# Routing steps of a mixture of experts put between the steps of the attention before it, with a row buffer of their own

### Which function is being tuned?

```python
x = x + mla_attention(rmsnorm(x, norm1_w), ...)      # 16 heads of 8 channels
x = x + moe(rmsnorm(x, norm2_w), ...)

def moe(x, gate_w, gate_b, W1, b1, W2, b2):
    top = jnp.argmax(x @ gate_w.T + gate_b, axis=-1)
    onehot = jax.nn.one_hot(top, 4)
    h = jax.nn.relu(einsum('btd,ehd->bteh', x, W1) + b1)     # 512 hidden
    y = einsum('bteh,edh->bted', h, W2) + b2
    return einsum('bted,bte->btd', y, onehot)
```

### What does the change do?

The routing steps of the eight units get times of their own in the attention's schedule of steps (0 is the start of slot 16, where the last batch is in its second slot): unit u begins at 5 + 5u, or when the second of its two batches has its residual added if that is later. They are issued between the attention's steps from there on, and what is left follows the attention. The row buffer leaves PR for a tile of its own with four units' or eight tiles' rows; tile loads are issued four tiles ahead instead of two, and wait for the tile eight before. T, gate and rank share PSUM bank 6.

```diff
-        ROWS = PR[:, :, :].rearrange("p a t -> p (a t)")[:, 0:8 * RW]
-        SRC = ROWS.rearrange("p (m t c) -> p m t c", m=2, t=4)
-        IN = ROWS.rearrange("p (r t c) -> p r t c", r=4, t=2)
+        row_tile = sb("row_tile", [P, 16 * RW])
+        ROWS, ROWS_U = row_tile[:, :], row_tile[:, :].bitcast(U32)
+        SRC = ROWS.rearrange("p (m t c) -> p m t c", m=4, t=4)
+        IN = ROWS.rearrange("p (r t c) -> p r t c", r=8, t=2)
...
+        ROUTE_FIRST, ROUTE_UNIT = 5, 5
+        RESID_AT = next(at for at, _, step, _ in STEPS["M"] if step == "project") + 0.5
+        def attention(eng, part, layer, route_part=None):
+            routes = [] if layer == 0 else route_steps()
...
-                for step, b, u in attention_slot(at):
+                for tau, _, step, b, u in attention_slot(at):
+                    while it is None and routes and routes[0][0] <= tau + (c - NB) * UNITS:
+                        _, unit, route_step = routes.pop(0)
+                        route_part(eng, route_step, batch(layer - 1, None, unit, 2, NU))
                     part(eng, "A" if b.layer == 0 else "M", step, b, u)
...
         def dve_e_stats(dve, b):
+            dve.wait_ge(S["resid_added"], (b.layer + 1) * NB + 2 * b.x + 2)
...
         def pe_e_T(pe, b):
             pe.wait_ge(S["e_normed"], b.n * 4 + 4)
-            wait(pe, S["e_hT"], b.n)
+            if b.x == 0:
+                pe.wait_ge(S["v_copied"], (b.layer + 2) * NB)
+            wait(pe, S["r_place"], b.n * 3)
...
         def sp_t_load(sp, f, j):
-            wait(sp, t_sent[n % 4], n // 4 * 32)
+            wait(sp, t_sent[n % 4], (n // 4 - 1) * 32)
...
-        ROUTE_ORDER = (("norm", 1), ("T", 1), ("hT", 1), ("route", 2), ("rank", 2), ("gate", 1), ("stats", 0), ("rstd", 0),
-                       ("sums", 2), ("place", 2), ("src", 1), ("send", 2))
-        TILE_ORDER = (("load", -2), ("weights", -1), ("hid", 0), ("relu", 0), ("T", -1), ("hT", -1), ("y", 1), ("out", 1),
+        ROUTE_AT = {"stats": 0, "rstd": 0, "src": 1, "norm": 2, "T": 2, "hT": 2, "gate": 3.5, "route": 3.5, "sums": 3.5,
+                    "rank": 5, "place": 5, "send": 5}
+        def route_steps():
+            steps = []
+            for u in range(NU):
+                begin = max(ROUTE_FIRST + ROUTE_UNIT * u, RESID_AT + UNITS * (2 * u + 1 - NB))
+                steps += [(begin + at, u, step) for step, at in ROUTE_AT.items()]
+            return sorted(steps, key=lambda e: e[:2])
+        TILE_ORDER = (("load", -4), ("weights", -1), ("hid", 0), ("relu", 0), ("T", -1), ("hT", -1), ("y", 1), ("out", 1),
...
-        def experts(eng, part, f):
+        def experts(eng, part, f, steps):
-            for k in range(NU + 2):
-                for step, d in ROUTE_ORDER:
-                    if 0 <= k - d < NU:
-                        route_part(eng, step, batch(f, None, k - d, 2, NU))
+            for _, u, step in steps:
+                route_part(eng, step, batch(f, None, u, 2, NU))
+            eng.wait_ge(S["resid_added"], (f + 2) * NB)
             counts(eng, f)
-            for k in range(-2, NTILE + 1):
+            for k in range(-4, NTILE + 1):
```

More of the change, by code:

```diff
@@ L253, in program @@
         RES = k32[2][:, 2 * DH:].rearrange("p (r t c) -> p r t c", r=4, t=2)
-        ROWS = PR[:, :, :].rearrange("p a t -> p (a t)")[:, 0:8 * RW]
-        SRC = ROWS.rearrange("p (m t c) -> p m t c", m=2, t=4)
-        SRC_ID = ROWS.bitcast(U32).rearrange("p (m t c) -> p m t c", m=2, t=4)
-        IN = ROWS.rearrange("p (r t c) -> p r t c", r=4, t=2)
-        IN_ID = ROWS.bitcast(U32).rearrange("p (r t c) -> p r t c", r=4, t=2)
+        row_tile = sb("row_tile", [P, 16 * RW])
+        ROWS, ROWS_U = row_tile[:, :], row_tile[:, :].bitcast(U32)
+        SRC = ROWS.rearrange("p (m t c) -> p m t c", m=4, t=4)
+        SRC_ID = ROWS_U.rearrange("p (m t c) -> p m t c", m=4, t=4)
+        IN = ROWS.rearrange("p (r t c) -> p r t c", r=8, t=2)
+        IN_ID = ROWS_U.rearrange("p (r t c) -> p r t c", r=8, t=2)
         OHS = sb("OHS", [P, 2, 16])
@@ L261, in program @@
         place = sb("place", [P, 20])
-        place_u = sb("place_u", [P, 2, 4], U32)
+        place_u = sb("place_u", [P, 4, 4], U32)
         tab = sb("tab", [P, 5, NE])
@@ L295, in program @@
         maxrow_landed = [sem(f"maxrow_landed{i}") for i in range(3)]
-        r_sent = [sem(f"r_sent{i}") for i in range(2)]
-        t_in = [sem(f"t_in{i}") for i in range(4)]
+        r_sent = [sem(f"r_sent{i}") for i in range(4)]
+        t_in = [sem(f"t_in{i}") for i in range(8)]
         t_sent = [sem(f"t_sent{i}") for i in range(4)]
@@ L922, in attention_slot @@
             order.sort(key=lambda e: e[:2])
-            return [e[2:] for e in order]
-        def attention(eng, part, layer):
+            return order
+        ROUTE_FIRST, ROUTE_UNIT = 5, 5
+        RESID_AT = next(at for at, _, step, _ in STEPS["M"] if step == "project") + 0.5
+        def attention(eng, part, layer, route_part=None):
+            routes = [] if layer == 0 else route_steps()
             def slot(it, c):
@@ L949, in attention @@
                 slot(None, c)
+            return routes
         def dve_part(dve, kind, step, b, u):
@@ L1050, in program @@
         TABLE_STEPS = 17
-        HID_BANKS, T_BANKS, Y_BANKS, RANK_BANK = ((0, 1), (2, 5)), (6, 7), (3, 4), 5
+        HID_BANKS, T_BANKS, Y_BANKS, RANK_BANK = ((0, 1), (2, 5)), (6, 7), (3, 4), 6
         def e_cols(b, t=None):
@@ L1068, in pool_e_rstd @@
             pool.wait_ge(S["e_moments"], v + 4)
+            if b.x == 0:
+                pool.wait_ge(S["x_normed"], NB * 2 + (b.layer + 1) * NB * 4)
             wait(pool, S["e_normed"], v)
@@ L1083, in dve_e_norm @@
             dve.wait_ge(S["e_rstd"], b.n * 4 + 4)
-            wait(dve, r_sent[b.m], b.use * 64)
+            wait(dve, r_sent[b.n % 4], b.n // 4 * 64)
             for t in range(4):
-                dve.tensor_scalar(SRC[:, b.m, t, 0:C], X1[:, e_cols(b, t)], rs[:, 3, t:t + 1], None,
+                dve.tensor_scalar(SRC[:, b.n % 4, t, 0:C], X1[:, e_cols(b, t)], rs[:, 3, t:t + 1], None,
                                   ALU.mult).then_inc(S["e_normed"], 1)
         def dve_e_src(dve, b):
-            dve.tensor_tensor(SRC[:, b.m, :, C:2 * C], X[:, e_cols(b)].rearrange("p (t c) -> p t c", t=4),
+            wait(dve, r_sent[b.n % 4], b.n // 4 * 64)
+            dve.tensor_tensor(SRC[:, b.n % 4, :, C:2 * C], X[:, e_cols(b)].rearrange("p (t c) -> p t c", t=4),
                               X1[:, e_cols(b)].rearrange("p (t c) -> p t c", t=4), ALU.add).then_inc(S["r_src"], 1)
-            dve.tensor_copy(SRC_ID[:, b.m, :, 2 * C], W["c_ids"][:, b.x * 4:b.x * 4 + 4]).then_inc(S["r_src"], 1)
+            dve.tensor_copy(SRC_ID[:, b.n % 4, :, 2 * C], W["c_ids"][:, b.x * 4:b.x * 4 + 4]).then_inc(S["r_src"], 1)
         def pe_e_T(pe, b):
             pe.wait_ge(S["e_normed"], b.n * 4 + 4)
-            wait(pe, S["e_hT"], b.n)
+            if b.x == 0:
+                pe.wait_ge(S["v_copied"], (b.layer + 2) * NB)
+            wait(pe, S["r_place"], b.n * 3)
             for t in range(4):
-                mm = pe.transpose(bank[6][:, t * P:(t + 1) * P], SRC[:, b.m, t, 0:C], ident[:, :])
+                mm = pe.transpose(bank[6][:, t * P:(t + 1) * P], SRC[:, b.n % 4, t, 0:C], ident[:, :])
             mm.then_inc(S["e_xT"], 1)
@@ L1109, in pe_e_gate @@
             pe.wait_ge(S["e_hT"], b.n + 1)
-            wait(pe, S["e_route"], b.n * 6)
             for t in range(4):
-                mm = pe.matmul(bank[7][:, t * NE:(t + 1) * NE], HT[:, b.m, t * P:(t + 1) * P], W["e_gate"][:, :],
+                mm = pe.matmul(bank[6][:, t * NE:(t + 1) * NE], HT[:, b.m, t * P:(t + 1) * P], W["e_gate"][:, :],
                                start=True, stop=True)
@@ L1123, in dve_e_route @@
             wait(dve, S["r_rank"], b.n)
-            dve.tensor_tensor(LG[:, :], bank[7][:, 0:16], W["rows"][:, 0:16], ALU.add).then_inc(s, 1)
+            dve.tensor_tensor(LG[:, :], bank[6][:, 0:16], W["rows"][:, 0:16], ALU.add).then_inc(s, 1)
             dve.wait_ge(s, v + 1)
@@ L1154, in pe_e_rank @@
             wait(pe, S["r_sums"], b.n * 2)
-            wait(pe, S["r_place"], b.n * 3)
-            dst, oh = bank[RANK_BANK], OH[:, b.m, :]
+            dst, oh = bank[RANK_BANK][:, 16:32], OH[:, b.m, :]
             pe.matmul(dst[:, 0:16], W["c_upto"][:, 0:P], oh, start=True, stop=False, skip_group_check=True)
@@ L1167, in dve_e_place @@
             dve.wait_ge(S["r_rank"], b.n + 1)
-            dve.tensor_tensor(place[:, 0:16], bank[RANK_BANK][:, 0:16], OH[:, b.m, :], ALU.mult).then_inc(s, 1)
+            dve.tensor_tensor(place[:, 0:16], bank[RANK_BANK][:, 16:32], OH[:, b.m, :], ALU.mult).then_inc(s, 1)
             dve.wait_ge(s, v + 1)
@@ L1171, in dve_e_place @@
             dve.wait_ge(s, v + 2)
-            dve.tensor_copy(place_u[:, b.m, :], place[:, 16:20]).then_inc(s, 1)
+            dve.tensor_copy(place_u[:, b.n % 4, :], place[:, 16:20]).then_inc(s, 1)
```

(28 more changed lines are left out.)

### What does the profiler show before the change?

The page is one execution under the profiler, slowest core; times in us unless marked ns, Lnnn a source line. Parts: engine busy times, 40 slices in busy tenths (PEclk is TensorE's granted clock), DMA queues, the critical chain, the costliest instruction groups (busy, mean ns, idle before and its releaser), DMA issues. The chain is left out here.

```text
span 1688.6 us, 36699 instructions
## 1 busy us (share of the span) xinstructions
PE 1339.4 (79%) x11318; PEld 984.0 (58%) x11318; DVE 992.8 (59%) x2725; ACT 730.4 (43%) x1638; POOL 499.5 (30%) x1023
## 2 busy tenths in 40 slices
PE   2688899999999997436875889956999999534777
PEld 1355566667777775335664667634777777433665
DVE  1665566678888883332224888846888887233122
ACT  1244455545555554003442666621555555300443
POOL 4111111123333320442332333332333331244133
PEclk7699899999999999556997999975999999755799
DMA  7443444433333221112222000002332322011221
GB/s 212 111 124 106 117 121 114 122 83 90 98 92 99 81 89 45 37 42 66 60 64 56 1 1 0 0 1 81 90 99 83 101 86 74 9 43 50 62 58 50
DMA packets 120004, 123.14 MB, mean 73 GB/s; under 512 B 44470, under 2 KB 100663, under 8 KB 119756
## 3 DMA queue, kind: packets, MB, share of 16 engines
q1 hardware_dynamic: 84796, 101.55, 21.0%
q0 software_dynamic: 5504, 12.63, 2.1%
q10 hardware_dynamic: 29584, 7.47, 2.1%
HBM read 81.58 MB, written 39.62 MB: 72 GB/s over the span
## 5 line engine op out<-in xcount | busy, mean ns | idle before, releaser
L634 ACT ACTIVATE PR<-bank 128x512 f32<-128x512 f32 x576 | 337.2, 595 | 277.4 <-PE bank L736 135.8
L458 DVE TENSOR_REDUCE NM<-bank 128x2 f32<-128x512 f32 x384 | 256.9, 685 | 57.1 <-PE bank L736 54.4
L732 PE MATMUL bank<-w_c_masks,w_c_identb 128*128 128x256 bf16 x768 | 218.7, 285 | 39.2 <-DMA k_tile<-k_dram 33.5
L461 DVE TENSOR_REDUCE NM<-bank 128x4 f32<-128x512 f32 x192 | 132.2, 689 | 67.4 <-PE bank L742 67.2
L800 PE MATMUL bank<-PR,VP 128*32 128x256 f32 (+1 forms) x3072 | 170.3, 341 | 0.0
L739 PE MATMUL bank<-w_c_masks,w_c_identb 128*128 128x512 bf16 x384 | 152.9, 398 | 11.2 <-ACT PR L634 5.4
L736 PE MATMUL bank<-k_tile,q_tile 72*128 72x256 bf16 x768 | 155.9, 286 | 0.0
L736 PE MATMUL bank<-q_tile,k_tile 75*128 75x256 bf16 x768 | 151.7, 280 | 0.0
L539 POOL TENSOR_TENSOR parts<-rest,parts 128x256 bf16<-128x256 f32 x96 | 64.5, 671 | 234.4 <-DVE parts L443 234.4
L800 PEld LDWEIGHTS bank<-PR,VP 128*32 128x32 f32 x3072 | 81.7, 111 | 76.0 <-issue 39.4
L732 PEld LDWEIGHTS bank<-w_c_masks,w_c_identb 128*128 128x128 bf16 x768 | 76.6, 100 | 77.0 <-issue 37.7
(11 more groups left out here) (226 smaller groups left out, 2829.9 us busy)
## 6 DMA issues: line engine op xcount, KB each, us to landing
q_tile<-q_dram SPq DMA_DIRECT2D x96, 288.0 KB
k_tile<-k_dram SPq DMA_DIRECT2D x288, 96.0 KB
PR<-rows_dram SPq DMA_DIRECT2D x38, 257.0 KB, 2.8
q_dram<-parts SPq DMA_DIRECT2D x144, 64.0 KB, 2.0
k_dram<-parts SPq DMA_DIRECT2D x144, 64.0 KB, 2.6
a_dram<-QKVG ACTq DMA_DIRECT2D x16, 384.0 KB, 4.6
RT<-a_dram SPq DMA_DIRECT2D x48, 128.0 KB, 2.6
w_e_w<-e_w SPq DMA_DIRECT2D x1, 2048.0 KB, 8.0
```

Of the source, the lines that this page charges most:

```text
L458: dve.tensor_reduce(NM[:, b.m, h:h + 3:2, 1], src[:, :].rearrange("p (h k) -> p h k", h=2), AX.X, ALU.max, negate=True).then_inc(S["score_ ...
L461: dve.tensor_reduce(NM[:, b.m, head(q, 0):head(q, 0) + 7:2, 0], src[:, :].rearrange("p (h k) -> p h k", h=4), AX.X, ALU.max, negate=True). ...
L634: act.activation(PR[:, u % PR_RING, :], bank[ST_BANK[u % 2]][:, :], ACT.Exp, scale=SCALE).then_inc(S["exps_done"], 1)
L732: pe.matmul(dst[:, :].rearrange("p (h t) -> p h t", h=2)[:, :, full * P:(full + 1) * P], identb[:, :], mask[:, 0:2, :], start=True, stop=F ...
```

### How long did it take before?

| | before |
|---|---|
| measured time, median of 3 runs | 1689.04 us (1674.64 to 1689.92) |
| profiled execution: time, span | 1690.37 us, 1688.6 us |
| TensorE matmul busy | 1339.4 us (79%) |
| VectorE busy | 992.8 us (59%) |
| ScalarE busy | 730.4 us (43%) |
| GpSimd busy | 499.5 us (30%) |
| mean granted TensorE clock | 0.861 |

### What was expected?

The prediction took serial routing units to hold the tail near 141 us and TensorE to set the tiles' pace. Routing gained nothing, tiles 17 us per layer, twice: 34 us, giving 1656 us, 8 times in 10 between 1618 and 1690.

### What happened to the run time?

Run time went down by 2.5%.

The changed kernel takes 1640.54 us (median of 4 runs, 1635.25 to 1647.87) beside 1681.84 us for the kernel before (4 runs): a ratio of 0.9752, 95% interval 0.9715 to 0.9789. The profiled execution took 1645.09 us, its span is 1643.3 us, its mean granted clock 0.86.

The account below looks back on a forecast made before the run.

Parts of the forecast that it names:

- both mechanisms: Routing: sends ahead of the next rstd on GpSimd make units serial; tiles: eight buffers remove loads' waits for buffer sends.
- the total of 34 us: Whole kernel: forecast gain of 17 us per layer, twice, all from the tiles.
- two terms of the sum: Tail and routing, 143 us becoming about 141, nothing gained; and the tiles, gaining 17 us per layer.
- The routing gains nothing.: Attention's tail and routing: eight serial links and the sends' landing make about 141 us where 143 stood.
- the 104 us of routing behind the attention: Between the attention's last residual and first tile load: 104 us of routing and table with nothing beside them.
- The size of the link: Routing chain from one unit to the next: 15 us, or 17 with attention steps queued between.
- the forecast's term, by which 143 us of tail and routing become 141: Tail and routing: 39 + 104 = 143 us before; eight links with the sends' landing make about 141.
- The tiles gain 17 us per layer, at near 5 us a tile.: Tile stage: load waits removed, TensorE sets the pace, near 5 us a tile instead of 6; 17 us per layer.
- Loads four tiles ahead.: Tile stage: together with eight buffers, loads four tiles ahead remove about 22 us of load waits after the first tile.
- The opposite outcome: Clock stays low in the tail: links 20 us, each layer loses 20, tiles return 5, about 1719 us; slower 0.08.

### Why was the prediction right?

The main cause of the 41 us: a tile load no longer waits for the send of the tile four before it. With eight tile slots in a memory of their own, and everything else as in the kernel before, the kernel took 1624.89 us, a ratio of 0.9639 against 0.9752 for the whole change, and each layer's tiles 82 us instead of 114 to 116. The other half of the change, the routing between the attention's steps, took some of that back: with it alone, and four tile slots as before, the ratio was 1.0061. The direction and both mechanisms were forecast; that the total of 34 us came so near the 41 measured is luck, as two terms of the sum were off in opposite directions.

- **"The routing gains nothing."** It was forecast that the 104 us of routing behind the attention would not vanish, since each unit's send (the transfer of its rows, issued by GpSimd) stands ahead of the next unit's rstd on GpSimd and so makes the units strictly serial. Right in what came of it. The order alone, put behind the attention, takes 17.0 us per unit where the kernel before took 12.7; the stretch from the last value projection to the tile table grew by 35 and 38 us per layer. Overlap with the attention returned 22 and 28. With the send moved behind the next rstd, the same stretch was 27 to 33 us shorter and the kernel took 1580.1 us: the send was in the chain, and without it there the interleaving pays, as the kernel with the eight slots alone took 1624.89 us. What the forecast missed is that the send is not the only such step. With the send moved the units are still serial, one per 14.8 us, because VectorE's order has the next unit's stats behind this unit's place; the transposes of a unit also wait for the place of the unit before, since transposes, gate and rank share a bank. No run takes these two away. The Trainium skill, "PSUM — Partial Sum Buffer", section "Engine vs sequencer instructions", states that the queues of ScalarE, VectorE and GpSimdE are strict FIFO; the trace agrees, with 82.9 us in which GpSimd stood at eight sends waiting for their places.

- **The size of the link.** Forecast 15 us for the time from one unit to the next, 17 with attention steps between; measured 18.7 in the mean of seven. So the forecast's term, by which 143 us of tail and routing become 141, should have been a loss: the stretch grew by 13.0 and 10.3 us. The forecast's 15 had rank, gate and transposes at the upper clock, while the granted clock was 0.50 to 0.76 over most of the tail, with TensorE standing up to 9.8 us at a unit's transposes. At 0.50 with no attention step between, the link took 17.0; the attention steps came on top of that. The forecast named the clock as a possible loss and left it out of the sum.

- **"The tiles gain 17 us per layer, at near 5 us a tile."** The mechanism was right, the size half: they gained 31.7 and 33.6 us, at 4.14 us a tile. The forecast took away the waits and kept TensorE's busy time. In the second layer's tiles of before, TensorE was busy for 94 of 116 us, so waits were 22 (20 of them for tile loads behind the first tile); after, it was busy for 81 of 82 us. The other 13 us are busy time that shrank, for the same 19 tiles: the clock averaged 0.90 after the first 10 us of before's tiles at 0.50, and stood at 1.00 through 74 us of the tiles after. That this does not come from the interleaved routing is shown by the run with the slots alone: behind 102 us of routing at clock 0.50, its tiles ran at 1.00. That it is the waits which had lowered the clock is argued from the traces: with the slots the waits and the lower clock went together, and in the tiles of before, for one, TensorE stood 3.18 us for a load up to 1600.13 us, and from 1600 to 1605 us the clock was 0.68, where it had been 1.00 from 1595 to 1600.

- **"Loads four tiles ahead."** The forecast counted this with the slots. It had no part: with loads two ahead in the order of steps, and eight slots, the tiles took the same 82 us. In the tile stage SyncE's list of steps holds only loads, so that a load goes out when its slot is free, wherever it stands in the order of the other engines' steps; the wait sets the lead.

- **The sum.** Two errors of opposite sign, 65 instead of 34 us gained on the tiles and 23 instead of nothing lost in the routing, left 42 by the profiles, beside 34 forecast and 41 measured. This is the part that was luck.

- **The opposite outcome** that was named, a kernel of 1719 us in which each layer's routing loses 20 us and its tiles give back 5, had its loss half true (13 and 10) and was refuted by the tiles.

What stays open: with the routing between the attention's steps but four tile slots, the tiles were 4 to 5 us shorter per layer than before, and the tail 5 us shorter than with the whole change, though the tail's steps are the same in both. Its tail ran at a higher clock in most windows; no run separates that. Each stretch is read from one execution, and executions differ by this much: the last value projection of the first F layer, ahead of everything that was changed, starts at 616.8 to 624.4 us in the six traces. So the loss of 13.0 and 10.3 us is sure in its sign, by the whole times of the kernels with and without it (ratios 0.9752 and 0.9639), and less so in its size.

### What carries over to other kernels?

When steps of one stage are laid between those of another, read each engine's order for a step that waits for the end of one unit and stands ahead of the start of the next: it makes the units serial, and through every engine that waits for them it slows the host stage too. Price a send and the next unit's first step on the same engine as one link, and put the one that nobody waits for last. Then read the other engines for the same pattern: here VectorE had it too, and kept the units serial when GpSimd no longer did. Where a buffer's round trip goes through memory, more slots can be worth more than the waits: here 20 us of waits per layer went, and with them 13 us of TensorE's busy time at the lower clock.

### What did the runs show of the hardware?

A round trip to memory costs much beside a tile of TensorE's work: a tile load of 257 KB took 2.7 to 3.1 us in the chain and a send's landing 2.2 to 3.0, while the tile's matmuls took 4.14. The Trainium skill, "SBUF — State Buffer", section "The DMA setup-cost knee", gives a fixed cost of about 2 us and a fit by which 257 KB would take about 2.6 us (an estimate from that page); the traces' 2.71 to 3.07 us lie a little above it.

A window's busy share did not tell the clock. In the tail of the changed kernel TensorE stood 5.2 us at a unit's transposes, then ran for 15.80 us without a gap, and was granted 0.50 (1.2 GHz) all the while:

```profile
1421.20:1437.00 15.80, 15.80 (x95) 11.29 (x95) 7.60 (x28) 4.22 (x7) 2.90 (x3) 0.50 0.05 18
```

The tiles of before, busy for 85.82 of 106 us with ten waits for loads, had 0.90, and the tiles after reached 1.00 within 8 us of their first matmul. What set the clock apart in these stretches no run here separates.
